# Attention scores on 64x64 quadrants instead of a block-diagonal query tile

### What is the reference?

```python
def local_attention(q, k, v):
    b, h, n, d = q.shape
    w = n // WINDOW                      # 256 // 64 = 4 windows
    bq = q.reshape(b, h, w, WINDOW, d) * QK_SCALE
    bk = k.reshape(b, h, w, WINDOW, d)
    bv = v.reshape(b, h, w, WINDOW, d)
...
    bk, bv = (look_around(bk), look_around(bv))   # window before, own window
...
    sim = jnp.einsum('bhwid,bhwjd->bhwij', bq, bk)
...
    mask = (i < j) | (i > j + WINDOW) | (j == -1)
    sim = jnp.where(mask, -jnp.finfo(sim.dtype).max, sim)
    attn = jax.nn.softmax(sim, axis=-1)
    out = jnp.einsum('bhwij,bhwjd->bhwid', attn, bv)
    return out.reshape(b, h, n, d)
```

### Which lines change?

The queries stay compact (`qt`, as the keys in `kt`), and the score matmuls take one head and one window each: the 64 rows of the head within its pair choose the row half of the array, the window's half of the tile the column half. A bank now holds one head of each pair (`e`) for a tile of two windows, so scores come two windows at a time, each maximum and exponential serves two windows of four heads, and all use 128 keys. Masks, V copies, the transposed probabilities (`pt`, now two buffers) and the program order of TensorE and VectorE follow.

```diff
-        qb = [sb(f"qb{i}", [128, NWIN, 4, 2, WIN]) for i in range(2)]
+        qt = [sb(f"qt{i}", [128, 4, T]) for i in range(2)]
...
-        pt = sb("pt", [128, 4, 2 * WIN])
+        pt = [sb(f"pt{i}", [128, 4, 128]) for i in range(2)]
...
-            for i in range(2):
-                po.memset(qb[i][:, :, :, :, :], 0.0)
...
-            def scores(n, w):
-
-                l, sl = spot(n)
-                if w % 2 == 0:
-                    pe.wait_ge(s["qt_out"], count(2, n, w // 2 + 1))
-                    pe.wait_ge(s["kt_out"], count(2, n, w // 2 + 1))
-                if n[1] or w >= 2:
-
-                    pe.wait_ge(s["exp_done"], count(4, n, w - 1))
-                b = w % 2
-                kind = (0, 1, 2, 1)[w]
-                n_keys = keys(w).stop
-                pe.matmul(heads4(b)[:, :, 0:n_keys], ident_bf[:, :],
-                          masks[:, kind, 0:n_keys].unsqueeze(1).to_broadcast([128, 4, n_keys]),
-                          start=True, stop=False)
+            def scores(n, tile):
+
+                l, sl = spot(n)
+                pe.wait_ge(s["qt_out"], count(2, n, tile + 1))
+                pe.wait_ge(s["kt_out"], count(2, n, tile + 1))
+                if n[1] or tile:
+
+                    pe.wait_ge(s["exp_done"], count(4, n, 2 * tile))
+                for e in range(2):
+                    pe.matmul(heads4(e), ident_bf[:, :], masks[:, tile, :].unsqueeze(1).to_broadcast([128, 4, 2 * WIN]),
+                              start=True, stop=False)
                 for h in range(4):
-                    q_blocks = qb[sl][:, w, h, :, :]
-                    if w == 2:
-                        for c, key in ((0, 2 * WIN), (WIN, WIN)):
-                            ins = pe.matmul(heads4(b)[:, h, c:c + WIN], q_blocks, kt[sl][:, h, key:key + WIN],
-                                            start=False, stop=(h == 3 and c > 0))
-                    else:
-                        key = 0 if w < 2 else 2 * WIN
-                        ins = pe.matmul(heads4(b)[:, h, 0:n_keys], q_blocks, kt[sl][:, h, key:key + n_keys],
-                                        start=False, stop=(h == 3))
+                    for half in range(2):
+                        w = 2 * tile + half
+                        at, n_keys = WIN * max(w - 1, 0), WIN if w == 0 else 2 * WIN
+                        for e in range(2):
+                            rows, cols = slice(DH * e, DH * e + DH), slice(WIN * half, WIN * half + WIN)
+                            ins = pe.matmul(heads4(e)[cols, h, 0:n_keys], qt[sl][rows, h, WIN * w:WIN * w + WIN],
+                                            kt[sl][rows, h, at:at + n_keys], start=False, stop=(h == 3))
                 ins.then_inc(s["score_ready"], 1)
...
-            def weigh_v(n, w):
...
+            def weigh_v(n, tile):
...
                 for h in range(4):
-                    for e in range(2):
-                        c = 128 * h + WIN * (w % 2)
-                        ins = pe.matmul(bank[3][DH * e:DH * e + DH, c:c + WIN],
-                                        vt[sl][keys(w), src, DH * (2 * h + e):DH * (2 * h + e) + DH],
-                                        pt[keys(w), h, WIN * e:WIN * e + WIN], start=True, stop=True)
-                if w % 2:
-                    ins.then_inc(s["pv_done"], 1)
+                    for half in range(2):
+                        src = (0, 0, 2, 1)[2 * tile + half]
+                        for e in range(2):
+                            c = 128 * h + WIN * half
+                            ins = pe.matmul(bank[3][DH * e:DH * e + DH, c:c + WIN],
+                                            vt[sl][:, src, DH * (2 * h + e):DH * (2 * h + e) + DH],
+                                            pt[e][:, h, WIN * half:WIN * half + WIN], start=True, stop=True)
+                ins.then_inc(s["pv_done"], 1)
```

TensorE's order of one step:

```diff
             def step(a, p, f):
                 if a:
                     scores(a, 0)
-                    scores(a, 1)
                 if f:
                     project_o(f, 1)
...
                     turn_x(p)
-                if a:
-                    scores(a, 2)
-                if p:
                     project(p, 0)
+                if a:
+                    turn_p(a, 1)
                 if f:
                     variance(f)
-                if a:
-                    scores(a, 3)
                 if p:
                     project(p, 1)
                 if a:
+                    scores(a, 1)
                     weigh_v(a, 0)
-                    turn_p(a, 1)
...
                 if a:
-                    weigh_v(a, 1)
                     turn_p(a, 2)
...
                 if a:
-                    weigh_v(a, 2)
                     turn_p(a, 3)
                 if p:
                     turn_qk(p, 1)
                     project(p, 5)
                 if a:
-                    weigh_v(a, 3)
+                    weigh_v(a, 1)
```

ScalarE's copy of the queries, and VectorE's maxima:

```diff
             def copy_q(n, tile):
...
-                for e in range(2):
-                    rows = slice(DH * e, DH * e + DH)
-                    ins = ac.activation(qb[sl][rows, 2 * tile:2 * tile + 2, :, e, :].rearrange("p w h q -> p h w q"),
-                                        bank[6][rows, :].rearrange("p (h w q) -> p h w q", h=4, w=2), ACT.Copy)
-                ins.then_inc(s["qt_out"], 1)
+                ac.activation(qt[sl][:, :, 128 * tile:128 * tile + 128], heads4(6), ACT.Copy).then_inc(s["qt_out"], 1)
...
             def maxima(n, w):
-                ve.wait_ge(s["score_ready"], count(4, n, w + 1))
-                ve.tensor_reduce(nmx[w % 2][:, :], heads4(w % 2)[:, :, keys(w)], AX.X, MAX, negate=True).then_inc(s["max_ready"], 1)
+                ve.wait_ge(s["score_ready"], count(2, n, w // 2 + 1))
+                ve.tensor_reduce(nmx[w % 2][:, :], heads4(w % 2), AX.X, MAX, negate=True).then_inc(s["max_ready"], 1)
```

VectorE's order of one step:

```diff
             def step(a, p, f):
                 if a:
                     maxima(a, 0)
+                    maxima(a, 1)
                     scale_qk(a, 1)
                 if f:
                     add_attention(f, 1)
                 if a:
-                    maxima(a, 1)
                     inv_sums(a, 0)
                     copy_k(a, 1)
...
                     copy_p(a, 0)
                     inv_sums(a, 1)
+                if f:
+                    variances(f)
+                if a:
+                    copy_p(a, 1)
+                if f:
+                    diagonal(f)
+                if a:
                     maxima(a, 2)
-                if f:
-                    variances(f)
-                if a:
                     maxima(a, 3)
                 if f:
-                    diagonal(f)
+                    scale_h(f)
                 if a:
                     inv_sums(a, 2)
-                    copy_p(a, 1)
-                if f:
-                    scale_h(f)
```

More of the change, by code:

```diff
@@ L120, in build @@
         masks_in = sb("masks_in", [128, 3, 2 * WIN])
-        masks = sb("masks", [128, 3, 2 * WIN], bf16)
+        masks = sb("masks", [128, 2, 2 * WIN], bf16)
         tabs = sb("tabs", [128, 2, 2, 2, DH])
@@ L296, in over_items @@
             step(None, None, (0, 2 * B - 1))
-        def keys(w):
-            return slice(0, WIN if w == 0 else 2 * WIN)
         def heads4(b):
@@ L441, in normalise @@
                 po.wait_ge(s["rr_ready"], count(4, n, w + 1))
-                p = pm[w % 2][:, :, keys(w)]
-                po.tensor_tensor(p, p, rr[w % 2][:, :].unsqueeze(2).to_broadcast([128, 4, keys(w).stop]), MUL
+                p = pm[w % 2][:, :, :]
+                po.tensor_tensor(p, p, rr[w % 2][:, :].unsqueeze(2).to_broadcast([128, 4, 2 * WIN]), MUL
                                  ).then_inc(s["pn_ready"], 1)
@@ L757, in turn_p @@
                 for h in range(4):
-                    ins = pe.transpose(heads4(2)[keys(w), h, :], pm[w % 2][:, h, keys(w)], ident[:, :])
+                    ins = pe.transpose(heads4(2)[:, h, :], pm[w % 2][:, h, :], ident[:, :])
                 ins.then_inc(s["p_turned"], 1)
-            def weigh_v(n, w):
+            def weigh_v(n, tile):
                 l, sl = spot(n)
[L763 to L768, removed]
+                pe.wait_ge(s["p_out"], count(4, n, 2 * tile + 2))
+                if tile or n[1]:
+                    pe.wait_ge(s["xa_ready"], count(2, n, tile))
+                if tile == 0:
                     pe.sem_inc(s["window_started"], 1)
                 for h in range(4):
-                    for e in range(2):
-                        c = 128 * h + WIN * (w % 2)
-                        ins = pe.matmul(bank[3][DH * e:DH * e + DH, c:c + WIN],
-                                        vt[sl][keys(w), src, DH * (2 * h + e):DH * (2 * h + e) + DH],
-                                        pt[keys(w), h, WIN * e:WIN * e + WIN], start=True, stop=True)
-                if w % 2:
-                    ins.then_inc(s["pv_done"], 1)
+                    for half in range(2):
```

(29 more changed lines are left out.)

### What does the profiler show before the change?

How to read it: one execution, slowest core, us unless ns; L and a number is a source line. 1 busy time by engine, 2 the same in 40 slices (tenths; PEclk the granted TensorE clock), 3 DMA queues, 4 the chain that set the end, 5 groups by cost and what they waited for, 6 DMA issues and landing times.

```text
span 604.4 us, 11945 instructions
## 1 busy us (share of the span) xinstructions
PE 509.3 (84%) x4008; PEld 379.4 (63%) x4008; DVE 416.0 (69%) x820; ACT 390.6 (65%) x1157; POOL 360.3 (60%) x363
## 2 busy tenths in 40 slices
PE   4986797635779999999999999997989898989864
PEld 2475675213557777767777777776767666767743
DVE  2865545557587686968778696878778696959532
ACT  2932112544778687787868878787878778787621
POOL 4344333338477595857759595776858494949310
PEclk9755656757999999999999999999999999999886
DMA  8400000000000000000000000000000000000000
GB/s 296 154 2 1 2 0 1 1 0 1 1 1 2 2 2 0 0 0 0 0 0 0 2 1 2 2 1 10 2 9 0 9 0 9 0 9 0 10 10 9
DMA packets 5616, 8.24 MB, mean 14 GB/s; under 512 B 848, under 2 KB 3792, under 8 KB 5456
## 3 DMA queue, kind: packets, MB, share of 16 engines
q1 hardware_dynamic: 5584, 7.83, 3.6%
HBM read 6.78 MB, written 1.05 MB: 13 GB/s over the span
## 4 chain that ended last, share of the span: by engine, by line
PE 39%; ACT 17%; issue 15%; DVE 14%; POOL 12%; DMA 1%; DVEq 0%; POOLq 0%; SPq 0%; ACTq 0%; PEldq 0%
PE bank L708 6%; DVE rot L1423 4%; POOL rot_s L428 4%; PE bank L741 4%; ACT pm L1063 4%; PE bank L718 4%; POOL rn L434 3%; PE bank L745 3%; PE bank L758 3%; PE bank L774 3%; ACT qb L1077 2%; POOL pm L443 2%; PE bank L836 2%; DVE rot L1415 2%; ACT L1097 1%
## 5 line engine op out<-in xcount | busy, mean ns | idle before, releaser
L428 POOL TENSOR_TENSOR rot_s<-qk,sin_t 128x256 f32<-128x256 f32 x128 | 116.1, 934 | 4.9 <-ACT qk L1050 2.8
L443 POOL TENSOR_TENSOR pm<-pm,rr 128x256 f32<-128x256 f32 (+1 forms) x64 | 67.3, 1051 | 65.4 <-DVE rr L1437 64.6
L708 PE MATMUL bank<-wqkv,fm 128*128 128x512 f32 x192 | 103.3, 624 | 3.0 <-ACT qk L1050 1.2
L434 POOL TENSOR_TENSOR rn<-ss,minus_half 128x16 f32<-128x16 f32 x32 | 99.7, 3115 | 4.9 <-DVE ss L1400 4.1
L1063 ACT ACTIVATE pm<-bank,nmx 128x128 f32<-128x128 f32 (+1 forms) x256 | 87.2, 356 | 8.0 <-DVE nmx L1433 5.3
L718 PE MATMUL bank<-ident,rot 128*128 128x128 f32 x256 | 41.6, 287 | 34.4 <-ACT qb L1077 19.2
L1433 DVE TENSOR_REDUCE nmx<-bank 128x4 f32<-128x256 f32 (+1 forms) x64 | 39.8, 623 | 41.5 <-PE bank L741 20.7
L774 PEld LDWEIGHTS bank<-pt,vt 128*64 128x64 f32 (+1 forms) x1024 | 35.0, 136 | 42.1 <-DVE pt L1441 28.6
L1049 ACT ACTIVATE qk_sq<-bank 128x512 f32<-128x512 f32 x64 | 38.6, 603 | 34.1 <-PE bank L708 33.5
L718 PEld LDWEIGHTS bank<-ident,rot 128*128 128x128 f32 x256 | 28.9, 144 | 43.5 <-issue 23.1
L1063 ACT ACTIVATION_READ_ACCUMULATOR pm<-bank,nmx 128x1 f32 x256 | 53.2, 208 | 0.0
(11 more groups left out here) (223 smaller groups left out, 1131.3 us busy)
## 6 DMA issues: line engine op xcount, KB each, us to landing
wqkv<-in_wqkv SPq DMA_DIRECT2D x1, 1536.0 KB, 8.0
x_fm<-in_x_fm SPq DMA_DIRECT2D x4, 256.0 KB, 5.0
out_x<-x_tok SPq DMA_DIRECT2D x8, 128.0 KB, 1.8
w<-in_w SPq DMA_DIRECT2D x1, 682.0 KB, 5.5
wo_sb<-in_wo SPq DMA_DIRECT2D x1, 512.0 KB, 8.8
w<-in_w SPq DMA_DIRECT2D x1, 384.0 KB, 9.4
tabs<-in_c_tabs SPq DMA_DIRECT2D x1, 256.0 KB, 5.0
wo_bd<-in_wo_bd SPq DMA_DIRECT2D x1, 256.0 KB, 9.5
```

The lines of the kernel that those rows point to most:

```text
L428: ins = po.tensor_tensor(rot_s[tile][:, kind, :, to], qk[tile][:, kind, :, fro], sin_t[:, l, tile, kind, to].unsqueeze(1).to_broadcast([12 ...
L434: po.tensor_tensor(rn[tile][:, :], ss[tile][:, :], minus_half[:, :], POW).then_inc(s["rn_ready"], 1)
L443: po.tensor_tensor(p, p, rr[w % 2][:, :].unsqueeze(2).to_broadcast([128, 4, keys(w).stop]), MUL).then_inc(s["pn_ready"], 1)
L708: pe.matmul(proj_bank(n, k)[:, :], fm[:, 128 * tile:128 * tile + 128], wqkv[:, l, INNER * kind:INNER * kind + INNER], start=True, stop=Tru ...
```

### How fast was the old version?

| | before |
|---|---|
| time, median of 3 runs | 607.33 us |
| profiled execution, span | 604.4 us |
| PE (TensorE matmul) busy | 509.3 us (84%) |
| PEld (weight load) busy | 379.4 us (63%) |
| DVE (VectorE) busy | 416.0 us (69%) |
| ACT (ScalarE) busy | 390.6 us (65%) |
| POOL (GpSimd) busy | 360.3 us (60%) |
| chain that ended last | PE 39%, ACT 17%, issue 15%, DVE 14%, POOL 12% |

### Did it help?

The edit cost 11.3% of the run time.

The changed kernel takes 676.18 us (median of 4 runs, 670.79 to 681.76), the kernel before 606.84 us on the same chip: a ratio of 1.113, 95% interval 1.1075 to 1.1191. It is slower by about 69 us. The profiled execution took 670.79 us, with a span of 668.9 us. It was the fastest of the four, with a mean granted clock of 0.885 against 0.853 to 0.867 in the others, and the ratio leaves out the slow one, 681.76 us.

A forecast was written before the change was run, and what follows sets the result against it. The prediction took the chain of waits between engines in fixed order as the bound, not TensorE's matmuls. A net loss of 3.2 us over 16 steps, about 51 us, gave 658 us, between 628 and 695.

The forecast's parts named there:

- late scores that make ScalarE wait: Second tile's scores behind the second projection: exponentials of window 2 start near 321.8 instead of 318.31, about 3.5 us later.
- The matmuls became cheaper: Scores on TensorE: 32 quadrant instructions in about 1.2 us a tile, plus two masks of 0.22 us each.
- some 2 us: TensorE's predicted gain in each step from the cheaper score matmuls.
- The head of the step: Step start: wider first maximum and an extra one ahead of the rotation's scaling roughly eat the saved query copy.
- The saved query copy: ScalarE gets queries out in one copy instead of two that took 1.19 us, saving about 0.6 us twice a step.
- 3.2 us net over 16 steps: Net loss taken for each step, one per batch entry and layer: about 51 us in all.
- The other side: Quadrants overlap fully, later copies absorb the delay, 1.2 us of ScalarE copies saved per step: near 590 us; faster 0.14.

### Why was the prediction right, and where its sum was short?

The time forecast was 658 us with a range of 628 to 695; 676.18 us was measured, against 606.84 before. Direction and range held. The mechanism named, late scores that make ScalarE wait, was there at its size; but it is one of several delays, and its removal alone gave back about 13 of the 69 us.

- **The main cause is the place of the work in each engine's fixed order, not the quadrant matmuls.** Issuing the second tile's scores earlier, the maximum of window 1 later, and the layer norm's variance with its spreading ahead of the work that then stood in front of it, with the quadrants left in, took the ratio to the kernel before from 1.113 to 1.027: about 52 of the 69 us. An undisturbed step of layer 0, one at a granted clock of 1.00 throughout, took 27.2 us then, against 30.4 in the changed kernel and 26.6 before. The other way round, the kernel before with nothing but its second two windows' scores moved late took 692.13 us, a ratio of 1.140, with a part of that going with a lower granted clock.
- **The wait was forecast at its place and size.** The prediction said that the exponentials of window 2 would start about 3.5 us late, since their scores stand behind a second projection that itself waits for ScalarE's copies. Counted from the last product with V, they start 3.85 us later than before, and ScalarE idles for 3.44 us there. Later work of the step had no slack to absorb it: an undisturbed step of layer 0 went from 26.6 to 30.4 us.
- **The matmuls became cheaper, as forecast, and it didn't show.** The forecast was 1.2 us for a tile of two windows; 1.08 us was measured. In an undisturbed step TensorE is busy for 1.3 us less (25.2 before, 23.9 after), where some 2 us were forecast. That work wasn't what the step waited for.
- **The head of the step was about even, as forecast, but not harmless.** The saved query copy and the later rotation cancel to 0.25 us at the first projection. But with the extra maximum ahead of the rotation's scaling, TensorE waits 1.44 us for that scaling. With this maximum alone moved back behind it, the wait was 0.84 us and the kernel took 654.01 us, 22 us less: more than the scores gave.
- **The step of the sum that was too small is "3.2 us net over 16 steps".** An undisturbed step lost 3.8 us in layer 0 and about 3.4 us in layer 1. The first step's copy of the turned hidden state (one per step) came 4.7 us later than before, at 184.06 instead of 179.35 us. A term was missing as well: TensorE's clock. The granted clock fell to 0.50 (1.2 of 2.4 GHz) just behind the 1.44 us wait in some steps. Of the 64.5 us by which the profiled spans differ, about 54 are by estimate the longer steps (8 times 3.8 and 7 times 3.4), 4.7 the later start and about 5 the steps with a lower clock. With five useless matmuls filling the wait, the clock stayed at 1.00 through the middle of the kernel and the time fell to 665.84 us, about 12 us less by the ratios. The prediction took TensorE's speed as constant.
- **The reason given for the loss was too simple on one point.** It treated the late scores as the one cause. With only these moved ahead again, the exponentials started 2.4 us earlier in the step, as expected, but the kernel took 662.57 us, not the 638 expected: the variance of the layer norm, now behind the scores, became the next wait, and an undisturbed step fell by 1.8 us in layer 0 and by 0.4 in layer 1. A delay of one chain hides the next chain that would limit.
- **The other side** (about 590 us, if the later work had slack) didn't happen. The 1.2 us of ScalarE copies were saved in each step (37.9 us in all before, 19.1 after), but with the late scores the later work had no slack. Even with the order mended the kernel took 625.42 us, 1.027 of the time before.

What stays open is that last 2.7%, about 16 us. With the order mended, undisturbed steps were still 0.6 us longer in layer 0, and 29.3 to 29.8 us against about 28.4 in layer 1, where two steps of 32 us also had a lower clock. That no maximum can start before the scores of both windows are written would fit (the first one starts 2.8 us behind the start of the product with V, against 1.8 us before), but no run took this apart.

### What carries over to other kernels?

In a software pipeline of engines with fixed orders, price a change by when its results become ready for the next engine, not by its instructions: here cheaper matmuls lost 11% because their place in the order moved behind a wait for another engine. After moving a late piece of work back, look at the chain again before judging the move, since the next wait may be right behind it. Where TensorE idles in a loop, look at the granted clock behind the gap, and add what a lower clock costs to the price of the idle time.

### What did the runs show of the hardware?

- Filling a 1.44 us gap of TensorE with five useless matmuls of 1.24 us in all took about 12 us off the kernel (1.113 to 1.094 of the time before). The granted clock, which had fallen to 0.50 six times between 180 and 600 us, each time just behind that gap (1.6 to 1.8 us in layer 1), stayed at 1.00 there. The Trainium skill, TensorE: Matmul & The Clock Gate, Part 1, says that "the default state is throttled, and activity releases the throttle"; the two kernels, which differ by these five matmuls alone, agree, with mean granted clocks of 0.853 to 0.885 without them and 0.890 to 0.899 with them.
- The length of one gap alone doesn't tell whether the clock falls. With the maximum of window 1 moved back, and so gaps of 0.84 us at that place, it stayed at 1.00 from 300 to 450 us but fell at 513 us. A gap of 1.60 us ahead of the third projection, in every step of the changed kernel and of the filled one, was not followed by a fall between 180 and 600 us.
- Neighbouring steps of one execution, in the kernel with the second tile's scores early again: 28.63 us at a clock of 1.00, and 31.29 us with a stretch of 7 us at 0.55 on average.
- Matmuls on 64x64 quadrants in 32 bits followed each other at 34 ns. The second tile, all of whose matmuls have 128 columns, and the first, half of whose have 64, both show 1.10 us for 32 in the timeline.
